# Memory attention on one core: the output product with its two operands exchanged

### What does this kernel compute?

```python
def _L0_xattn_ref(hidden_states, memory_tokens, memory_mask):
    scale = 1.0 / jnp.sqrt(D)
    scores = jnp.einsum('bsd,bmd->bsm', hidden_states, memory_tokens) * scale
    scores = jnp.where(memory_mask[:, None, :], scores, -1e30)
    attn = jax.nn.softmax(scores, axis=-1)
    readout = jnp.einsum('bsm,bmd->bsd', attn, memory_tokens)
    valid_b = jnp.any(memory_mask, axis=-1)
    return jnp.where(valid_b[:, None, None], readout, 0)
...
x = _layernorm(x + _L0_xattn_ref(x, ctx_2048, mask_BxS2_bk0), axis=-1)
```

### Which lines change?

The output product is computed turned: the keys are the stationary operand, two halves of 128 columns, and the turned probabilities (100 columns) are the moving one. Its result, 128 x 200, is copied to SBUF by ScalarE at the end of its step and turned back by TensorE behind the scores of the next step, into a bank of `probs_ps`, from where VectorE takes it. In VectorE's list the residual of row b - 2 goes behind the second copy, the scaling is now that of row b - 3 and goes ahead of the maximum, and the copy of the turned x goes behind the maximum. In GpSimd's list the lower parts go ahead of the power.

```diff
--- before.py
+++ after.py
@@ -1768,6 +1768,7 @@
 
 
 
     SCALE = float(DIM) ** -0.5
     HIDDEN = NEG / SCALE
     AHEAD = AHEAD_ROWS
@@ -1794,7 +1795,8 @@
         any_key = mem.sbuf("any_key", [SEQ, 1])
         part_sum = mem.sbuf("part_sum", [SEQ, 2])
         inv_sum = mem.sbuf("inv_sum", [SEQ, 1])
-        factor = mem.sbuf("factor", [SEQ, 1])
+        factor = [mem.sbuf(f"factor{p}", [SEQ, 1]) for p in range(2)]
+        out_t = mem.sbuf("out_t", [128, KD, SEQ])
         summed = mem.sbuf("summed", [SEQ, DIM])
         stats = mem.sbuf("stats", [SEQ, 6])
         mean_var = mem.sbuf("mean_var", [SEQ, 2])
@@ -1815,6 +1817,7 @@
         scores_done, max_ready, probs_ready = mem.sem("scores_done"), mem.sem("max_ready"), mem.sem("probs_ready")
         probs_turned, probs_copied, attended = mem.sem("probs_turned"), mem.sem("probs_copied"), mem.sem("attended")
         chunk_read = mem.sem("chunk_read")
+        out_copied, out_turned = mem.sem("out_copied"), mem.sem("out_turned")
         summed_done, var_ready, rstd_ready, x_new = (mem.sem("summed_done"), mem.sem("var_ready"),
                                                      mem.sem("rstd_ready"), mem.sem("x_new"))
         factor_ready = mem.sem("factor_ready")
@@ -1953,12 +1956,12 @@
 
                 def step(b, p):
                     chain.begin(KD * b)
+                    for k in range(1 if number(b) and b == LAST_ROW else KD):
+                        low_parts(b, p % 2, k)
                     if not number(b) or b >= 2:
                         power(b - 2)
                     if not number(b) or b + 2 < BATCH:
                         front(b + 2, (p + 2) % AHEAD)
-                    for k in range(1 if number(b) and b == LAST_ROW else KD):
-                        low_parts(b, p % 2, k)
 
                 front(0, 0)
                 first_mask()
@@ -2038,6 +2041,12 @@
                                                     ACT.Copy)
                     last.then_inc(probs_copied, 1)
 
+                def out_copy(b):
+                    act.wait_ge(attended, b + 1)
+                    after(act, out_turned, b)
+                    nc.scalar.activation(out_t[:, :, :], out_ps[:, 0:KD * SEQ].rearrange("p (k s) -> p k s", k=KD),
+                                         ACT.Copy).then_inc(out_copied, 1)
                 def step(b, p, j):
                     ahead = not number(b) or b < LAST_ROW
                     following, turn_of = (p + 1) % AHEAD, j + (p + 1) // AHEAD
@@ -2052,6 +2061,8 @@
                         key_copy(b + 1, following, 5)
                     for c in range(CHUNKS):
                         probs_copy(b, p, c)
+                    if not number(b) or b >= 1:
+                        out_copy(b - 1)
 
                 for u in range(1, TURNS, 2):
                     key_copy(0, 0, u)
@@ -2062,6 +2073,7 @@
                         step(AHEAD * j + p, p, j)
                 for p in range(AHEAD):
                     step(BATCH - AHEAD + p, p, BATCH // AHEAD - 1)
+                out_copy(LAST_ROW)
                 act.wait_ge(rest_ready, KD * BATCH)
                 write_part(act, LAST_ROW, LAST_ROW % 2, 1, 0)
                 for n in range(1, N_PARTS):
@@ -2112,6 +2124,8 @@
                         pe.wait_ge(probs_ready, b + 1)
 
                     after(pe, probs_copied, CHUNKS * b + c - 1 if not number(b) or CHUNKS * b + c >= 1 else 0)
+                    if c == 0 and (not number(b) or b >= 2):
+                        pe.wait_ge(summed_done, b - 1)
                     bank = probs_ps[:, (CHUNKS * p + c) % 2, :]
                     for n in range(FOUR):
                         t = FOUR * c + n
@@ -2120,18 +2134,29 @@
                                                    probs[:, t * TILE:t * TILE + rows], ident[0:SEQ, 0:SEQ])
                     last.then_inc(probs_turned, 1)
 
-                def attend(b, p, tiles):
-                    if tiles[0] == 0:
+                def attend(b, p, places):
+                    if places[0] == 0:
                         pe.wait_ge(probs_copied, CHUNKS * (b + 1))
-                        after(pe, summed_done, b)
-                    for t in tiles:
+                        after(pe, out_copied, b)
+                    for place in places:
+                        k, t = divmod(place, TILES)
                         rows = tile_rows(t)
-                        last = nc.tensor.matmul(out_ps[0:SEQ, 0:DIM], probs_t[0:rows, t, :], keys[p][0:rows, t, :],
-                                                start=(t == 0), stop=(t == TILES - 1))
-                        if t == TILES - 1:
+                        last = nc.tensor.matmul(out_ps[:, k * SEQ:(k + 1) * SEQ], keys[p][0:rows, t, k * 128:(k + 1) * 128],
+                                                probs_t[0:rows, t, :], start=(t == 0), stop=(t == TILES - 1))
+                        if place == KD * TILES - 1:
                             last.then_inc(attended, 1)
-                        elif t % FOUR == FOUR - 1:
+                        elif k == KD - 1 and t % FOUR == FOUR - 1:
                             last.then_inc(chunk_read, 1)
+                def turn_out(b, p):
+                    pe.wait_ge(out_copied, b + 1)
+                    pe.wait_ge(probs_copied, CHUNKS * (b + 2) if not number(b) or b + 2 <= BATCH else CHUNKS * BATCH)
+                    bank = probs_ps[:, (CHUNKS * p) % 2, :]
+                    for k in range(KD):
+                        last = nc.tensor.transpose(bank[0:SEQ, k * 128:(k + 1) * 128], out_t[:, k, :], ident[:, :])
+                    last.then_inc(out_turned, 1)
 
                 def step(b, p, j):
                     ahead = not number(b) or b < LAST_ROW
@@ -2139,8 +2164,10 @@
                     following, turn_of = (p + 1) % AHEAD, j + (p + 1) // AHEAD
                     before = (p - 1) % AHEAD
                     scores(b, p)
+                    if not number(b) or b >= 2:
+                        turn_out(b - 2, p)
                     at = 0
-                    for u, width in enumerate((2, 2, 2, 2, 1, 1, 0)):
+                    for u, width in enumerate((4, 4, 4, 4, 2, 2, 0)):
                         if ahead:
                             turn(b + 1, following, turn_of, u)
                         if behind and width:
@@ -2148,10 +2175,10 @@
                         at += width
                     turn_probs(b, p, 0)
                     if behind:
-                        attend(b - 1, before, (TILES - 2,))
+                        attend(b - 1, before, range(KD * TILES - 4, KD * TILES - 2))
                     turn_probs(b, p, 1)
                     if behind:
-                        attend(b - 1, before, (TILES - 1,))
+                        attend(b - 1, before, range(KD * TILES - 2, KD * TILES))
                     turn_probs(b, p, 2)
 
                 for u in range(TURNS):
@@ -2163,7 +2190,10 @@
                         step(AHEAD * j + p, p, j)
                 for p in range(AHEAD):
                     step(BATCH - AHEAD + p, p, BATCH // AHEAD - 1)
-                attend(LAST_ROW, AHEAD - 1, range(TILES))
+                turn_out(LAST_ROW - 1, 0)
+                attend(LAST_ROW, AHEAD - 1, range(KD * TILES))
+                pe.wait_ge(summed_done, LAST_ROW)
+                turn_out(LAST_ROW, 0)
 
             @block.vector
             def _(dve):
@@ -2210,21 +2240,22 @@
                     nc.vector.tensor_scalar(neg_max[:, :], part_max[:, 0:1], part_max[:, 1:2], -SCALE, ALU.max,
                                             ALU.mult).then_inc(max_ready, 1)
 
-                def sums(b):
+                def sums(b, p):
 
                     dve.wait_ge(probs_ready, b + 1)
-                    after(dve, summed_done, b)
+                    after(dve, summed_done, b - 1 if not number(b) or b >= 1 else 0)
                     nc.vector.tensor_scalar(any_key[:, :], neg_max[:, :], -SCALE * HIDDEN / 2, None, ALU.is_lt)
                     chain(nc.vector.tensor_scalar(inv_sum[:, :], part_sum[:, 0:1], part_sum[:, 1:2], None, ALU.add))
                     chain(nc.vector.reciprocal(inv_sum[:, :], inv_sum[:, :]))
-                    nc.vector.tensor_scalar(factor[:, :], inv_sum[:, :], any_key[:, 0:1], None,
+                    nc.vector.tensor_scalar(factor[p % 2][:, :], inv_sum[:, :], any_key[:, 0:1], None,
                                             ALU.mult).then_inc(factor_ready, 1)
 
-                def residual_norm(b, p):
-                    dve.wait_ge(attended, b + 1)
+                def residual_norm(b, p, bank_row):
+                    dve.wait_ge(out_turned, b + 1)
                     dve.wait_ge(factor_ready, b + 1)
                     after(dve, x_new, b)
-                    nc.vector.scalar_tensor_tensor(out=summed[:, :], in0=out_ps[0:SEQ, 0:DIM], scalar=factor[:, 0:1],
+                    turned_out = probs_ps[0:SEQ, (CHUNKS * bank_row) % 2, 0:DIM]
```

(19 more changed lines are left out.)

### What did one profiled run look like?

The page is one execution under the profiler, slowest core; times in us unless marked ns, Lnnn a source line. Parts: engine busy times, 40 slices in busy tenths (PEclk is TensorE's granted clock), DMA queues, the critical chain, the costliest instruction groups (busy, mean ns, idle before and its releaser), DMA issues. The chain is left out here.

```text
span 3074.3 us, 100395 instructions
## 1 busy us (share of the span) xinstructions
PE 2920.0 (95%) x35373; PEld 2054.7 (67%) x35392; DVE 2124.5 (69%) x3824; ACT 1684.1 (55%) x3378; POOL 1483.4 (48%) x2417
## 2 busy tenths in 40 slices
PE   7999899999989999996999799999999999998998
PEld 5777566666655566565777477777777777776455
DVE  4666477777745555554555589989989989986566
ACT  3555466566511111112555378888888888886443
POOL 3555688888800000001544445555555555553565
PEclk9999899999999999997999799999999999999999
DMA  5000299999840000006000068888888888885010
GB/s 137 1 0 1 75 231 233 241 241 236 237 147 14 14 14 0 9 7 149 12 0 0 4 161 191 190 190 192 188 189 192 188 189 192 190 188 121 30 39 32
DMA packets 207445, 358.59 MB, mean 117 GB/s; under 512 B 36508, under 2 KB 162636, under 8 KB 199644
## 3 DMA queue, kind: packets, MB, share of 16 engines
q1 hardware_dynamic: 206028, 355.90, 47.7%
q10 hardware_dynamic: 1296, 1.12, 0.1%
HBM read 264.72 MB, written 85.07 MB: 114 GB/s over the span
## 5 line engine op out<-in xcount | busy, mean ns | idle before, releaser
L2833 DVE TENSOR_REDUCE cross_part_max<-cross_max_ps 100x2 f32<-100x960 f32 (+1 forms) x768 | 855.1, 1155 | 89.4 <-PE cross_max_ps L2738 46.9
L2650 ACT ACTIVATE cross_probs<-cross_prob_ps 124x400 f32<-124x400 f32 x1536 | 731.2, 502 | 174.8 <-PE cross_prob_ps L2750 122.0
L2750 PE MATMUL cross_prob_ps<-cross_query_op,cross_key_op 108*128 108x100 bf16 x6144 | 525.3, 209 | 7.0 <-issue 3.3
L2750 PEld LDWEIGHTS cross_prob_ps<-cross_query_op,cross_key_op 108*128 108x128 bf16 x6144 | 363.9, 97 | 206.9 <-ACT cross_probs L2650 70.8
L2734 PE MATMUL cross_max_ps<-cross_key_op,cross_query_op 96*100 96x480 bf16 (+1 forms) x1536 | 460.2, 373 | 2.2 <-DVE cross_part_max L2833 2.2
L2768 PE MATMUL cross_out_ps<-cross_probs,cross_values 120*32 120x100 f32 x12288 | 343.9, 252 | 0.0
L1072 ACT ACTIVATE moe_tanh_g<-moe_gate_ps 128x512 f32<-128x512 f32 (+1 forms) x112 | 61.7, 551 | 464.8 <-PE moe_up_ps L1125 464.8
L2768 PEld LDWEIGHTS cross_out_ps<-cross_probs,cross_values 120*32 120x32 f32 x12288 | 259.1, 110 | 30.8
L787 DVE TENSOR_REDUCE attn_row_max<-attn_score_ps 100x8 f32<-100x800 f32 x128 | 127.1, 993 | 203.6 <-PE attn_score_ps L627 200.1
L1059 POOL TENSOR_TENSOR moe_rstd<-moe_var_eps,shared_minus_half 128x4 f32<-128x4 f32 x7 | 7.1, 1009 | 536.8 <-DVE moe_var_eps L1277 536.8
L1949 POOL TENSOR_TENSOR memory_parts<-memory_rest,memory_zeros 128x1464 bf16<-128x1464 f32 x63 | 206.9, 3285 | 78.2 <-DVE memory_rest L2193 78.2
(11 more groups left out here) (258 smaller groups left out, 5877.3 us busy)
## 6 DMA issues: line engine op xcount, KB each, us to landing
cross_key_op<-key_parts SPq DMA_DIRECT2D x384, 183.0 KB, 2.8
key_parts<-memory_parts SPq DMA_DIRECT2D x567, 122.0 KB
cross_key_op<-key_parts SPq DMA_DIRECT2D x384, 122.0 KB, 2.7
memory_keys<-in_ctx SPq DMA_DIRECT2D x32, 1320.0 KB
cross_keys<-in_ctx SPq DMA_DIRECT2D x32, 1320.0 KB
cross_key_op<-key_parts SPq DMA_DIRECT2D x384, 61.0 KB, 3.4
memory_keys<-in_ctx SPq DMA_DIRECT2D x32, 124.0 KB
cross_keys<-in_ctx SPq DMA_DIRECT2D x32, 124.0 KB
```

Of the source, the lines that this page charges most:

```text
L2650: nc.scalar.activation(probs[:, c, i, :], prob_ps[0:LAST, i % 2, 0:FOUR_Q], ACT.Exp, scale=SCALE).then_inc(probs_ready, 1)
L2750: last = nc.tensor.matmul(prob_ps[0:FULL, i % 2, n * SEQ:(n + 1) * SEQ], key_op[g][:, c, i, n * TILE:n * TILE + FULL], query_op[:, FOUR * ...
L2833: nc.vector.tensor_reduce(part_max[:, h:h + 2, c], max_ps[0:SEQ, 2 * pair:2 * pair + 2, 0:chunk_width(c)], AX.X, ALU.max).then_inc(max_tak ...
```

### How long did it take before?

| what | value |
|---|---|
| time, median of three | 3072.01 us |
| the profiled execution's own time | 3076.3 us |
| its span | 3074.3 us |
| busy over the span: PE, VectorE, ScalarE, GpSimd | 95%, 69%, 55%, 48% |
| the stage, 380 to 860 us of the span: PE busy | 466.52 of 480.00 us |
| the same: VectorE, ScalarE, GpSimd busy | 344.92, 284.86, 395.26 us |
| the same: share of the DMA engines, granted clock | 0.91, 1.00 |
| start of the first score product, eight steps apart | 481.38 and 612.31 us |
| the same, two steps in a row | 563.88 and 579.42 us |
| in that step: copy of the turned x (L2180) | from 570.54, 0.37 us |
| in that step: maximum (L2208, L2209, L2210) | from 570.83; 1.15, 0.65 and 0.21 us |

### What did the forecast say?

TensorE was taken to bound the stage, VectorE just keeping up. Product work hardly changed; VectorE's new order made TensorE wait, counted as 1.8 us for 28 steps, 50 us, giving 3122 us, range 3075 to 3146.

### Faster or slower?

Change in run time: +2.1%.

The changed kernel takes 3142.58 us (median of 4 runs, 3141.24 to 3143.06) against 3074.2 us before in the same comparison: ratio 1.0214, 95% interval 1.0197 to 1.0231, so about 66 us slower (the two medians differ by 68.4 us). The profiled execution has a span of 3141.0 us against 3074.3, 66.7 us more.

What follows compares the result with a forecast made beforehand.

Steps and rivals of the forecast that it cites:

- The length of the wait: TensorE's second key turn: the bank is wanted at 572.5 to 572.7, VectorE's copy ends at 575.2, so about 2.6 us.
- the 18.2 forecast: TensorE's step in this stage: 15.5 us becomes about 18.2, with the wait, then the 6.9 us of before to the next scores.
- 1.8 us a step: Loss counted over 28 steps, 50 us; average step before 16.4 us, part of the long steps' excess hidden in the wait.
- The prediction's way to a faster kernel: Scaling before GpSimd, 0.4 us; product records 0.09 us; wait 0.4 us; about 3060 us; faster by over 0.2%: chance 0.15.

### Why the prediction had the direction right and the size too small

**Main cause.** Most of the loss comes from VectorE's new order and not from the exchanged product. The scaling of a finished row waits for a running operation of GpSimd, 2.6 to 2.7 us, and in its new place it holds up the maximum and the copy of the turned x out of the PSUM bank into which TensorE must turn the next keys. TensorE stood idle for that copy in 28 steps, 43.5 us in all (2.0 us before). Three runs enclose it. With this order alone put into the kernel before, old product and all, it took 3129.3 us against 3076.07, 53 of the 66 us. With the exchanged product kept, the copy of x ahead of the maximum and the scaling behind the second copy, it took 3113.57 us against 3076.06; with only the scaling moved from there to a place between GpSimd's long operations, it took 3075.98 us against 3078.71 for the kernel before.

**The scaling waits.** The prediction said that the scaling is short by itself and lasts until GpSimd's operation ends. That was right: all 27 scalings in the stage of the changed kernel ended 0.15 us after an operation of GpSimd, it took 2.60 us when it was cut to 32 of 256 columns, and 0.41 us with all columns where none of GpSimd's long operations ran. The Trainium skill ("SBUF — State Buffer", "Who interferes with whom") says that a VectorE operation in a mode that uses both ports, as `tensor_scalar` from SBUF to SBUF can, and a GpSimd operation lock each other out for a whole instruction. By that rule the wait is that of the rest of GpSimd's operation whatever the scaling's width, and the 2604 ns for 32 columns agree. It also says that a VectorE operation with at most one input in SBUF, outside those modes, does not contend with GpSimd; the copies of keys, whose input lies in PSUM, agree, with 656 to 662 ns all through the stage.

**The product.** Each matmul of the output product leaves two records in the trace. The prediction priced the 48 records of the exchanged product, each with a load of 128 columns and 100 moving ones, at 0.106 us each, from products of the next stage with 8 moving columns, and expected 5.1 us a step where 24 records of 256 moving columns had taken 5.2. The trace has 0.89 us for eight, 0.111 each, 5.3 us a step. The Trainium skill ("TensorE: Matmul & The Clock Gate", "LDWEIGHTS (loading the stationary operand)") gives a load as its columns divided by 1.2 in ns, which for 128 makes an estimate of 107 ns; the trace agrees to a few ns. So streaming 100 columns a record in place of 256, with twice the records, bought nothing here. The turn back took 0.22 us where about 0.25 was expected, and each of the six turns of keys 0.02 us more (0.48 against 0.46), which the prediction had not counted. All in all TensorE's undisturbed step without waits grew by 0.5 us (16.0 against 15.5), where the prediction had 0.15.

**The length of the wait.** The prediction said that TensorE would stand 2.6 us a step for the copy of x; start to start it was 1.4 to 2.0 in nearly all steps, 1.7 on average. VectorE's rest parts, ahead of the scaling, ended in most steps 5.7 us after the first score product and not 6.3, since ScalarE hardly waited for a DMA before the high part any more (0.2 us in all from 500 to 700 us, 17.5 before, of which 0.64 in the step that the prediction read). TensorE also came to the bank 0.2 to 0.3 us later.

**The step that failed: nothing counted for the clock.** The undisturbed step of 17.7 us was below the 18.2 forecast, and yet the average was 18.38. In 11 of 28 steps TensorE, after standing idle for the copy of x, was granted half its clock (0.50) for some 3.5 us while it worked on, which cost 1.7 us each, 19 us in all. The prediction treated the wait as its own full price and had no term for the clock. With a wait priced 0.9 us too long and the clock left out, it was partly luck that the error stayed at 20 us. It also took 16.4 us as the average step before, from eight steps; over 28 it is 16.14. So 1.8 us a step should have been 2.24, and the 5 us by which the stage's end is longer (the last rows are turned back one after the other) was left out: 3122 was forecast, 3142.58 measured, inside the range of 3075 to 3146. The prediction's way to a faster kernel adds up to 3066 and not 3060 by its own terms (0.6 us saved and 0.4 waited in each of 28 steps); neither half of it came, as no scaling got through before GpSimd and a product record took 0.111 us and not 0.09.

| term, over 28 steps | us |
|---|---|
| wait for the copy of x, start to start, 1.7 each | +48 |
| half clock in 11 steps, 1.7 each | +19 |
| longer undisturbed step, 0.5 each | +14 |
| what the steps before had over 15.5 on average, 16.14 - 15.5 each | -18 |
| later end of the stage | +5 |
| sum; the spans differ by 66.7 | +68 |

**What stays open.** The price of the exchanged product alone wasn't isolated; nor was the part of GpSimd's new order and of the residual's new place, though both stand in the run that is level with the kernel before. In that run the product's half microsecond a step and the longer end are made up by the long steps that the early scaling removed and that the kernel before still has; the early scaling wasn't tried with the old product, which may be faster still. Nor is it shown why a wait of the same length is followed by the lower clock in some steps and not in others.

### What carries over to other kernels?

When the order of an engine's list is changed, look for what stands ahead of the copy that frees a bank for the bounding engine, and price each operation at its duration in the new place: one that waits for another engine has no duration of its own. On VectorE, put a short SBUF-to-SBUF `tensor_scalar` between GpSimd's long operations; here that move alone took the kernel from 3113.57 to 3075.98 us, while the place the change chose met GpSimd's operation every time. A new wait of TensorE can cost more than its length: here 19 us of lower clock came on top of 48 us of waits. And fewer moving columns don't always make a product cheaper: behind a load of 128 columns, a record with 100 moving columns took 0.111 us and one with 8 still 0.106.

### What did the hardware show that was not expected?

An idle time of TensorE of 1.5 to 2.2 us in a stream that was otherwise busy was followed, about 1 us after the work resumed, by half the clock for 3.5 us in 11 of 28 steps. The length of the idle time doesn't decide it: waits of 1.48 us were followed by the lower clock and waits of 1.78 and 1.83 us were not. Nor does it decide how long the lower clock lasts. With the exchanged product, the copy of x first and the scaling behind the second copy, after 2.18 us idle, it lasted about 7 us, through score products whose group of four took 3.52 us instead of 1.85; with VectorE's new order alone put into the kernel before, after waits of up to 2.90 us, it lasted some 3.5 us.

VectorE and GpSimd hold each other up in both directions. GpSimd's first operation on the rest parts took 4.00 us in the 26 cases of the changed kernel where VectorE's second rest part ran beside it for 1.51 us, and 2.62 to 2.64 us in the 27 where none did. So the scaling, which follows that rest part, waits for almost the whole of GpSimd's operation and not for the end of one.

Moving one operation to a seemingly freer place could make things worse: the changed kernel with the copy of x ahead of the maximum and the scaling behind the second copy took 3113.57 us, where the first move alone gave 3104.31 and the second alone 3098.51 us.
